# Softmax sums applied after the second product, inverted in one piece and spread over the partitions by DMA, with a new order of all stages

## The edit

The exponentials are no longer scaled. VectorE inverts all 8 sums of a tile's 128 rows in one instruction; a DMA writes them to DRAM, heads first (1,024 pieces of 4 bytes); two more DMAs read them back, each row of 128 inverses to 64 partitions. The product with the values is taken out of PSUM by VectorE, which multiplies it by the spread inverses, where ScalarE copied it before. The buffer of the spread values is one that the attention did not use. GpSimd has no part in it any more. All places in SLOTS and BANKS are new; SyncE gets a queue of its own there.

```diff
-                        scaled = even_scaled[b] if e == 0 else odd_scaled[b]
-                        pe.wait_ge(scaled.sem, scaled.next())
+                        wait_evacuated(made[b, l, f"scores{2 * k + e}"])
...
-                    full(use, to_act, last)          # attention_values
+                    full(use, to_dve, last)
...
+                def store_sums(b, l, t):
+                    sp.wait_ge(inverted[b].sem, inverted[b].next())
+                    sp.dma_start(inverse_sums[b, t, :, :].rearrange("h p -> p h"), rsum[b][:, t, :],
+                                 allow_slow_non_contiguous=True).then_inc(sums_stored[t][b].sem, 16)
+
+                def spread_sums(b, l, t):
+                    sp.wait_ge(sums_stored[t][b].sem, sums_stored[t][b].next(16))
+                    for i in range(2):
+                        sp.dma_start(spread[b][t][i * D:(i + 1) * D, :, :],
+                                     inverse_sums[b, t, i:H:2, :].unsqueeze(0).broadcast_to([D, H // 2, P])).then_inc(sums_spread[t][b].sem, 16)
...
-                def scale_odd(b, l, t):               # GpSimd
-                    use = made[b, l, f"scores{2 * t + 1}"][0]
-                    pool.wait_ge(use.free, use.value)
-                    odd = rsum[b][:, t, 1:H:2]
-                    link(g.tensor_tensor(odd, odd, minus_one[:, :], ALU.pow))
-                    part = probs[b][t][:, 1:H:2, :]
-                    g.tensor_tensor(part, part, odd.unsqueeze(2).broadcast_to([P, 4, P]), ALU.mult)\
-                     .then_inc(odd_scaled[b].sem, 1)
...
-                def scale_even(b, l, t):              # VectorE
-                    use = made[b, l, f"scores{2 * t}"][0]
-                    dve.wait_ge(use.free, use.value)
-                    link(V.reciprocal(rsum[b][:, t, 0:H:2], rsum[b][:, t, 0:H:2]))
-                    part = probs[b][t][:, 0:H:2, :]
-                    V.tensor_tensor(part, part, rsum[b][:, t, 0:H:2].unsqueeze(2).broadcast_to([P, 4, P]), ALU.mult)\
-                     .then_inc(even_scaled[b].sem, 1)
+                def invert_sums(b, l, t):
+                    for i in range(2):
+                        use = made[b, l, f"scores{2 * t + i}"][0]
+                        dve.wait_ge(use.free, use.value)
+                    V.reciprocal(rsum[b][:, t, :], rsum[b][:, t, :]).then_inc(inverted[b].sem, 1)
+
+                def scaled_values(b, l, t):
+                    use = made[b, l, f"values{t}"][0]
+                    dve.wait_ge(sums_spread[t][b].sem, sums_spread[t][b].next(32))
+                    V.tensor_tensor(hT[b, l][:, :, t * P:(t + 1) * P], wait_full(use)[:, :].rearrange("p (h t) -> p h t", h=4),
+                                    spread[b][t], ALU.mult).then_inc(use.free, 1)
```

Places of the four sequences in the queues of TensorE, ScalarE, VectorE, GpSimd and (after) SyncE, for the first tile of layer 1:

```diff
-        "scaled0": (None, None, ( 80,  71, 117, 107), ( 36,  33,  53,  49)),
-        "values0": ((113, 101, 158, 143), ( 79,  67, 119, 102), None, None),
+        "scaled0": (None, None, ( 92,  81, 127, 106), None, (  4,   0,  12,   8)),
+        "spread0": (None, None, None, None, (  6,   2,  13,   9)),
+        "values0": ((109, 110, 162, 135), None, ( 99,  89, 141, 114), None, None),
```

More of the change, by code:

```diff
@@ L30 @@
 LAYERS = (1, 2)
-TENSOR, SCALAR, VECTOR, GPSIMD = range(4)
+TENSOR, SCALAR, VECTOR, GPSIMD, SYNC = range(5)
 GATES, LNG, LNB, LG, LB, B1, BI, BF = 0, 40, 44, 48, 50, 52, 64, 65
@@ L40 @@
     "setup": {
[L41 to L46, removed]
+        "picks": (None, None, None, (  0,), None),
+        "masks": (None, None, None, (  2,), None),
+        "scale_weights": (None, (  2,), None, (  3,), None),
+        "scale_tables": (None, None, None, (  4,), None),
@@ L47 @@
+        "split_biases": (None, None, (  2,), None, None),
+        "fold_biases": ((  6,), None, (  9,), None, None),
     },
     MLSTM: {
[L49 to L57, removed]
[9 rows of a table removed]
-        "outputs_norm": (None, None, ( 37,  25,  70,  58), None),
-        "outputs0": (( 54,  48,  94,  86), ( 29,  26,  55,  46), None, None),
-        "outputs1": (( 55,  49,  95,  87), ( 30,  27,  57,  47), None, None),
@@ L70 @@
-        "mlstm_project": (( 57,  51,  99,  92), None, ( 44,  38,  82,  74), ( 20,  18,  37,  32)),
-        "mlstm_residual": (None, None, ( 49,  40,  88,  76), ( 23,  19,  40,  34)),
-        "mlstm_out": (None, None, ( 52,  42,  91,  78), None),
-    },
-    1: {
-        "layer_in": (( 72,  58, 114, 100), ( 39,  31,  76,  62), None, None),
[18 rows of a table removed]
[L94 to L97, removed]
[3 rows of a table removed]
-        "mlp_down": ((153, 131, 199, 178), None, (128, 106, 167, 152), None),
-    },
@@ L103 @@
-    2: {
-        "layer_in": ((155, 133, 201, 180), (115,  95, 159, 141), None, None),
[18 rows of a table removed]
[L123 to L126, removed]
[3 rows of a table removed]
-        "mlp_down": ((241, 250, 251, 252), None, (204, 217, 219, 221), None),
-        "final_stats": (None, None, (206, 218, 220, 222), ( 84,  85,  86,  87)),
-        "final": (None, None, (208, 223, 225, 224), None),
+        "x_stats": (None, None, (  0,   6,   8,   5), (  1,   5,   7,   6), None),
@@ new lines @@
+        "x_norm": (None, None, (  1,  10,  12,  11), None, None),
+        "x_turn": ((  0,   9,  53,  26), (  0,   6,  26,  14), None, None, None),
+        "gates": ((  1,  11,  60,  28), (  1,   8,  32,  16), (  3,  13,  47,  24), None, None),
+        "heads_q": ((  3,  13,  62,  38), (  3,  10,  31,  19), None, None, None),
+        "gate_bias": ((  4,  14,  63,  32), None, (  7,  15,  50,  26), None, None),
+        "heads_k": ((  2,  18,  58,  39), None, (  4,  16,  51,  31), None, None),
@@ new lines @@
+        "heads_v": (( 27,  17,  64,  46), ( 15,  13,  33,  22), None, None, None),
+        "heads_o": ((  8,  12,  57,  47), (  5,   9,  30,  23), None, None, None),
[9 rows of a table added]
+        "outputs_norm": (None, None, ( 36,  30,  79,  52), None, None),
+        "outputs0": (( 48,  40, 104,  71), ( 24,  20,  66,  41), None, None, None),
+        "outputs1": (( 49,  41, 105,  74), ( 25,  21,  67,  42), None, None, None),
+        "mlstm_project": (( 51,  43, 108,  78), None, ( 42,  34,  88,  60), ( 18,  16,  38,  28), None),
@@ new lines @@
+        "mlstm_residual": (None, None, ( 44,  37,  96,  62), ( 19,  17,  40,  30), None),
+        "mlstm_out": (None, None, ( 53,  39,  98,  68), None, None),
+    },
+    1: {
+        "layer_in": (( 70,  52, 119,  91), ( 37,  27,  76,  55), None, None, None),
[20 rows of a table added]
+        "residual": ((128, 113, 169, 156), None, (110,  94, 148, 136), None, None),
+        "shifted": ((134, 115, 175, 160), None, (113,  95, 154, 139), ( 45,  39,  55,  50), None),
+        "shifted_norm": (None, None, (122,  97, 159, 145), None, None),
+        "mlp_in": ((142, 124, 185, 168), ( 97,  84, 136, 120), None, None, None),
[3 rows of a table added]
+        "mlp_down": ((151, 138, 197, 176), None, (132, 121, 173, 155), None, None),
+    },
@@ new lines @@
+    2: {
+        "layer_in": ((154, 140, 199, 178), (108,  95, 147, 128), None, None, None),
[20 rows of a table added]
+        "residual": ((217, 204, 238, 226), None, (196, 181, 221, 206), None, None),
+        "shifted": ((220, 232, 242, 228), None, (198, 215, 225, 209), ( 64,  66,  68,  65), None),
+        "shifted_norm": (None, None, (200, 217, 226, 210), None, None),
+        "mlp_in": ((224, 241, 246, 235), (173, 181, 182, 177), None, None, None),
[3 rows of a table added]
+        "mlp_down": ((236, 251, 252, 244), None, (218, 236, 238, 227), None, None),
+        "final_stats": (None, None, (219, 237, 239, 228), ( 67,  70,  71,  69), None),
+        "final": (None, None, (222, 240, 241, 232), None, ( 33,  32,  35,  34)),
@@ L133 @@
     },
 }
-STORED = (1, 0, 3, 2)
 BANKS = (
-    "0123456701243756017543601273546073461203754206154302615704326537210421603574162074162035741036257140",
-    "3624076243015376756012546013413470167034210423564273514356120763450723156041567243124536047530162546",
-    "2736215326134052706342507142506731427527031603724153726415370261542730645130645207415721540361547032",
-    "61023654710654720634720643207512350176",
+    "0123456701234651270651304265710342063547210635213056427136540271540271563271327135267450312456725642",
@@ L143 @@
+    "1570364562710342564562457103103510463234651740124247601576152037415203741376405726105427364273450134",
+    "5263041527410524765213714027614514350174263507126352146074267140352163527146023604523762176215032716",
+    "04751604372605713264051376042513706453",
 )
@@ L201, in __init__, with block_kernel @@
         self.full, self.full_at = None, 0
-def block_kernel(nc, x, mlstm_w, small, bias_rows, w_out_in, wqkv, wo, w1, w2, rotary, out):
+def block_kernel(nc, x, mlstm_w, small, bias_rows, w_out_in, wqkv, wo, w1, w2, rotary, out, inverse_sums):
     ctx = ExitStack()
@@ L230, in block_kernel @@
         minus_half = sb("minus_half", [P, H])
-        minus_one = sb("minus_one", [P, H // 2])
```

(31 more changed lines are left out.)

## The computation

```
# 8 heads of 64; windows of 64 tokens; each token sees its own window and the one before
sim  = einsum('bhwid,bhwjd->bhwij', bq, bk)          # q and k are l2-normalised and rotated
attn = softmax(where(mask, -max, sim), axis=-1)      # exp(sim - m) / sum(exp(sim - m))
out  = einsum('bhwij,bhwjd->bhwid', attn, bv)
x    = x + out @ wo
```

## Where the time went without the edit

| | before |
|---|---|
| time, median of 3 runs | 319.51 us (319.37 to 319.53) |
| the profiled execution: time, span of its slowest core | 319.19 us, 317.5 us |
| busy: TensorE, VectorE, ScalarE, GpSimd | 265.2, 238.1, 201.5, 198.2 us |
| GpSimd busy, 160 to 190 us / 220 to 250 us / 250 to 280 us | 27.62 / 22.07 / 28.57 us |
| VectorE busy in the same three stretches | 23.89 / 20.86 / 22.09 us |
| TensorE busy in the same three stretches | 26.62 / 28.03 / 23.58 us |
| chain that ended last, by engine | VectorE 45%, TensorE 19%, GpSimd 14%, ScalarE 10% |
| pieces of the odd heads' scaling on the chain, 240 to 280 us | at 254.78, 264.61 and 275.32 us (three pairs of L827 and L829) |

### Its profile

The page is one execution under the profiler, slowest core; times in us unless marked ns, Lnnn a source line. Parts: engine busy times, 40 slices in busy tenths (PEclk is TensorE's granted clock), DMA queues, the critical chain, the costliest instruction groups (busy, mean ns, idle before and its releaser), DMA issues.

```text
span 317.5 us, 6918 instructions; the slowest of 8 cores (314.0 to 317.5 us)
## 1 busy us (share of the span) xinstructions
PE 265.2 (84%) x2525; PEld 193.5 (61%) x2528; DVE 238.1 (75%) x561; ACT 201.5 (63%) x548; POOL 198.2 (62%) x242
## 2 busy tenths in 40 slices
PE   0898999898987978599797889896999888679991
PEld 0565565597553636477566558765766667568891
DVE  2697188889889989899678787479538886853586
ACT  1366624783351428998289898965997886964340
POOL 7474111134398159777999899769837999933112
PEclk9997899999997989999799999997999999979997
DMA  6960000000000000000000000000000000000002
GB/s 141 328 220 2 1 2 0 2 1 2 2 0 0 3 0 3 2 0 2 1 2 0 3 1 2 2 1 2 0 3 0 2 0 2 3 1 2 2 0 66
DMA packets 3507, 6.41 MB, mean 20 GB/s; under 512 B 401, under 2 KB 2449, under 8 KB 3346
## 3 DMA queue, kind: packets, MB, share of 16 engines
q1 hardware_dynamic: 3186, 5.42, 5.7%
q10 hardware_dynamic: 288, 0.56, 0.5%
HBM read 5.45 MB, written 0.52 MB: 19 GB/s over the span
## 4 chain that ended last, share of the span: by engine, by line
DVE 45%; PE 19%; POOL 14%; ACT 10%; issue 8%; DMA 3%; DVEq 1%; SPq 0%; POOLq 0%
DVE prod L1176 8%; POOL rs L811 4%; ACT work L949 4%; POOL rotr L804 4%; DVE stats L1025 3%; DVE ss L1179 3%; DVE smax L1197 3%; DMA x_in<-x 3%; PE bank L612 2%; DVE qT L1148 2%; DVE qT L1144 2%; DVE work L1125 2%; PE bank L613 2%; PE bank L624 2%; DVE xb L1038 2%
## 5 line engine op out<-in xcount | busy, mean ns | idle before, releaser
L949 ACT ACTIVATE work<-bank,nbias,rs 128x128 f32<-128x128 f32 x128 | 57.0, 470 | 5.7 <-DVE nbias L1199 5.6
L804 POOL TENSOR_TENSOR rotr<-prod 128x256 f32<-128x256 f32 x64 | 45.6, 735 | 20.5 <-DVEq L1184 18.9
L811 POOL TENSOR_TENSOR rs<-ss,minus_half 128x8 f32<-128x8 f32 x32 | 53.9, 1685 | 2.9 <-POOL rotr L804 2.0
L537 PE MATMUL bank<-wqkv_sb,sT 128*128 128x512 f32 x96 | 49.5, 640 | 4.1 <-ACT sT L914 2.1
L1176 DVE TENSOR_TENSOR prod<-bank,rot 128x1024 f32<-128x1024 f32 x32 | 39.1, 1221 | 11.7 <-ACT sqr L929 4.8
L780 POOL TENSOR_SCALAR veps<-mv 128x2 f32<-128x2 f32 x28 | 6.5, 234 | 45.5 <-DVEq L1032 45.1
L537 PEld LDWEIGHTS bank<-wqkv_sb,sT 128*128 128x128 f32 x96 | 17.6, 203 | 19.8 <-issue 12.9
L929 ACT ACTIVATE sqr<-bank 128x512 f32<-128x512 f32 x32 | 18.9, 605 | 16.1 <-PE bank L537 16.0
L949 ACT ACTIVATION_READ_ACCUMULATOR work<-bank,nbias,rs 128x1 f32 x128 | 27.7, 217 | 0.0
L789 POOL TENSOR_SCALAR_AFFINE_SELECT work<-work 128x512 f32<-128x512 f32 x16 | 10.6, 684 | 27.4 <-ACTq L903 27.4
L1197 DVE TENSOR_REDUCE smax<-bank 128x4 f32<-128x512 f32 x32 | 21.8, 683 | 2.7 <-PE bank L568 2.0
(11 more groups left out here) (151 smaller groups left out, 703.9 us busy)
## 6 DMA issues: line engine op xcount, KB each, us to landing
wqkv_sb<-wqkv_in SPq DMA_DIRECT2D x1, 1536.0 KB, 13.3
work<-w_in SPq DMA_DIRECT2D x1, 682.0 KB, 8.4
x_in<-x SPq DMA_DIRECT2D x4, 128.0 KB, 8.2
mw<-mlstm_w_in ACTq DMA_DIRECT2D x1, 512.0 KB, 8.1
mw<-mlstm_w_in SPq DMA_DIRECT2D x1, 512.0 KB, 7.9
wo_sb<-wo_in SPq DMA_DIRECT2D x1, 512.0 KB, 13.8
out<-x SPq DMA_DIRECT2D x4, 128.0 KB, 1.9
work<-rotary_in SPq DMA_DIRECT2D x1, 384.0 KB, 10.3
```

Source lines behind the costliest of these rows:

```text
L537: T.matmul(use.tile[:, :], sT[b][:, t * P:(t + 1) * P], wqkv_sb[:, l - 1, w * HD:(w + 1) * HD], start=True, stop=True))
L804: g.tensor_tensor(r[:, w, :, a:a + 32], prod[w][:, 0, :, a:a + 32], prod[w][:, 1, :, o:o + 32], ALU.add).then_inc(g_step.sem, 1)
L811: return g.tensor_tensor(rs[b][:, t, w, :], ss[b][:, t, w, :], minus_half[:, 0:H], ALU.pow)
L949: ins = A.activation(probs[b][t][:, h, :], use.tile[:, j * P:(j + 1) * P], ACT.Exp, scale=rs[b][:, t, 0, h:h + 1], bias=nbias[b][:, t, h:h ...
```

## Expected

The chain was taken to run over VectorE until about 152 us, GpSimd from 240 to 278 us, then TensorE. 319.5 - 6 (GpSimd pairs) - 2 (earlier transposes, new order) + 1.5 (new waits) = 313 us, range 304 to 323 us.

## On the chip

Slower: a run takes 47.2% more time than it did.

The changed kernel takes 469.75 us (468.06 to 473.27, 4 runs) against 319.44 us before: a ratio of 1.472, 95% interval 1.464 to 1.481. It is 150 us slower.

The account below looks back on a forecast made before the run.

Parts of the forecast that it names:

- Bound and saving: Chain on VectorE until about 152 us, GpSimd 240 to 278 us, then TensorE; the gain comes in the GpSimd stretch.
- three pairs of its pieces: GpSimd stretch of the chain: odd heads' inversion and scaling, 0.97 and 1.04 us a pair, 6 us off the path.
- the new order: Transposes starting right after the exponentials, together with the reordered queues, may give 2 us more.
- Work of VectorE: VectorE loses the 14.2 us even product, gains 16 multiplying evacuations at 683 ns, about 11 us: some 3 us gained.
- Delay of the DMA pair: Store of 1,024 small pieces, wait and two loads: at least 4 to 6 us in series, estimated 7 to 10 us.
- waits where I had 1.5: Allowance added to the forecast time for new waits: 1.5 us.
- Room in VectorE's queue: At least seven places between inversion and multiplication in VectorE's queue; transposes, copies and the value product run during the DMA delay.
- The other side: DMA pair outlasts those places; VectorE waits 1 us net at each of 16 evacuations, ending near 325 us; slower 0.27.

## Review

### Why the prediction was wrong

The main cause of the 150 us is the store of the inverse sums. It writes 4 KB as 1,024 pieces of 4 bytes side by side in DRAM, and such a store takes a median of 17.1 us from issue to landing, while VectorE, which works its queue strictly in order, waits. With the same 4 KB written as 128 pieces of 32 bytes, all waits and loads kept, the store took 1.4 us and the kernel 303.7 us in place of 469.8. With the pieces of 4 bytes put 64 bytes apart, and loads that read rows of the input in place of the sums, the store took 3.5 us and the kernel 315.4 us; with the same loads and the pieces put back side by side, 14.8 us and 477.2 us. So places side by side are not enough, and many small pieces are not either; it is slow where both come together. Whether the size of the pieces or their number counts was not tried apart.

- *Bound and saving.* I forecast that GpSimd's share leaves the chain between 240 and 278 us and that three pairs of its pieces, 6 us, come off with it. GpSimd did leave the chain, and the saving was put too small: with the 32-byte store GpSimd is 1% of the chain where it was 14%, its busy time falls from 198.2 to 162.3 us, and the kernel is 15.7 us faster than before; I had 8 us for it with the new order. In the kernel before, the three pairs were only 6.05 us of GpSimd's chain there; the rest was its work on q and k (rotation and inverse norms), which the change keeps and which left the chain too. How the gain divides between the work removed and the new order was not tried, so it does not show that the 6 us came from the pairs.
- *Work of VectorE.* The new evacuation was put at 683 ns after a product of the same size out of PSUM; it takes 692 ns. Right.
- *Delay of the DMA pair.* This is the step that failed. I took one DMA from two rows, 1.9 and 2.9 us, so two in series as 4 to 6 us, and estimated 7 to 10 us "since a store of 4-byte pieces is like neither row". The two loads without the store fit such a row: 3.1 us. The store did not fit at all: 17.1 us, and with it the loads rose to 7.0 us, 24 us together. The two rows were also a choice; the same view of the kernel before has four loads of 128 KB (x_in<-x) that land in a median of 8.2 us, at the start of the kernel beside the weights. With the pieces 64 bytes apart the two DMAs took 3.5 + 3.6 = 7.1 us, about what I had assumed, and the kernel 315.4 us, 2 us from the forecast. That nearness is luck: about 16 us saved where I had 8, and about 12 us of waits where I had 1.5. The upper end of the range, 323 us, hardly allowed for a miss in a term of which the text itself says that no row resembles it.
- *Room in VectorE's queue.* I counted "at least seven places between inversion and multiplication" and let them cover the delay. In one tile of layer 1 the work between them covers 8 us; the DMA chain of that tile needed 25.6 us, and VectorE stood for 17.65 us. With a store of 1.4 us the same places suffice: 4.0 us of idle time over all 16 evacuations.
- *The other side.* The way to a slower kernel was named rightly (VectorE stands in its queue at each of the 16 evacuations), but at 1 us net each, ending near 325 us (16 us of waits against the 8 us forecast as saved would make 327.5 us); it stood 9.3 us each on average. Either end lies above 323 us, where the range stopped, although slower was given 0.27. More was lost than those waits: 148.7 us of them against 4.0 us with the 32-byte store is 144.7 us, while the spans differ by 164.7 us. TensorE's busy time for the same 2,528 products is 293.6 us against 260.7 us in that kernel; its mean granted clock is 0.82 against 0.97, and where it ran out of work during a wait, the granted clock of a stretch fell to 0.50. Slower products between the waits are thus part of the remaining 20 us; how large a part was not measured.

What the slow store takes longer comes after the DMA engines' own work. They are busy with it for 0.46 us (a share of 0.23 over 2.00 us), and for the same 0.46 us (0.17 over 2.72 us) with the pieces 64 bytes apart. The Trainium skill, "DMA: Bandwidth & Descriptors", Anatomy of one DMA (its part on DMAs that GpSimd issues; these went out on SyncE's queue), states that a DMA's last descriptor signals only once the data are confirmed written, and that this can take surprisingly long where the target is HBM, the chip's DRAM. The trace agrees: of the 12.4 us that one store held up the loads, the DMA engines show work only in the first two, and none in the ten after. The Trainium skill, "DMA: Bandwidth & Descriptors", Specifications, has read-modify-write for transfers below 512 bytes. By that alone the 32-byte pieces would be slow as well, and they landed in 1.4 us; so size below that bound does not tell a slow store from a quick one here.

About half of that time seems to be a wait for a second core. In the timelines of all eight cores of the changed kernel, loads wait for a store 104 times; 13 times it took less than 10 us (8.1 to 9.4 us from the issue of the store to that of the loads). Each time the core with the neighbouring number (0 and 1, 2 and 3, 4 and 5, 6 and 7) issued its own store 0.9 to 3.9 us later, and that one took 16.2 to 18.6 us. One such case, first core 4, then core 5 (start us, us, queue, line, DMA; times count from each core's first instruction, so this supposes that they start together):

```profile
290.33 0.37 SPq L718 DMA_DIRECT2D inverse_sums<-rden  x1
298.66 1.24 SPq L725 DMA_DIRECT2D th<-inverse_sums  x2
```

```profile
291.34 0.36 SPq L718 DMA_DIRECT2D inverse_sums<-rden  x1
309.58 1.22 SPq L725 DMA_DIRECT2D th<-inverse_sums  x2
```

So a store seems to take some 8 us by itself and to stand behind the neighbour's where that came first; no run on one core alone tested it. With the pieces 64 bytes apart it was at most 5.8 us on any core. Even 8 us for the store alone, with 3.1 us for the loads, is more than the 7 to 10 us that I had assumed.

What the memory does in the silent ten microseconds stays open. Pieces side by side may be held up by one another since they share a unit of writing, or since they fall on one part of the DRAM, which pieces 64 bytes apart, over sixteen times the room, do less; the runs do not tell these apart.

### What to carry to other kernels

Price a DMA that turns a small tile around element by element by how its pieces lie in DRAM, not by its bytes: 4 KB took 17.1 us here and 1.4 us with one piece a partition. Before a result is sent through DRAM and waited for by an engine that works strictly in order, measure that very store once, and compare the sum of the chain with the time that the work between covers. In one tile here a chain of 25.6 us against 8 us of cover left VectorE standing for 17.65 us, and such waits came to 142.3 us over the kernel; with a chain of 7.1 us they came to 14.1 us, and one of 4.4 us was free. None of the kernels with a quick store applies the right sums to the right queries, so whether the change can have one stays open. And where no row resembles a new transfer, that term should widen the range, above all on the side where a queue stands still.

### What the runs showed of the hardware

- Stores of 1,024 pieces of 4 bytes side by side in DRAM landed in a median of 14.8 and 17.1 us, of the same pieces 64 bytes apart in 3.5 us, of 128 pieces of 32 bytes in 1.4 us.
- For most of a slow store's time the DMA engines show no activity (share 0.00 from 195 to 205 us), so a low DMA share does not mean that DMA is not the bound: it is 45% of the chain here.
- In the changed kernel every store whose loads were issued less than 10 us after it (13 of 104 cases, 8.1 to 9.4 us) was followed within 0.9 to 3.9 us by one of the core with the neighbouring number, which took 16.2 to 18.6 us.
- Loads landed later in the kernels with such stores, even loads from other memory: 7.0 and 9.4 us on the slowest core against 3.0 and 3.1 us with a quick store or none. In the changed kernel the medians of the eight cores run from 3.4 to 11.2 us; what holds the loads up was not tried.
